# Node tiles of 32 instead of 64, hi and lo selection columns in one matmul, two product banks, in a two-layer graph kernel on one core

## The chip, the core and the metric

One Trainium2 core runs the whole program in one launch. Its engines work side by side and meet at semaphores: TensorE (PE, with weight loads as PEld), VectorE (DVE), ScalarE (ACT), GpSimd (POOL) and SyncE (SP, here only DMA issue). The metric is the device time of the core in microseconds (us), as the median of several runs. One further run is taken with the profiler; its rows are what this text reads.

## What is computed

```python
h = jnp.maximum(_layernorm(x, axis=-1), 0.0)
# layer 0: relational, 32 relations, 8 bases
weight = jnp.einsum('rb,bio->rio', w_comp, bases)
h_rel = jnp.einsum('ni,rio->rno', h, weight)
msg = h_rel[etype, src] * norm
x = x + jax.ops.segment_sum(msg, dst, num_segments=n_nodes) + h_bias
# layer 1: degree-normalised
h = jnp.maximum(_layernorm(x, axis=-1), 0.0)
deg = segment_sum(ones, row); dis = rsqrt(deg); norm = dis[row] * dis[col]
x = x + relu(segment_sum(norm[:, None] * (h @ W.T + b)[row], col))
```

There are 1250 nodes with 512 features and 40,000 edges, sorted by their target `dst`. The targets are uneven: node numbers go as the square of a uniform draw, so low numbers have far more edges.

## The kernel before, in words

**Layer 0 is turned around.** For a tile of target nodes the kernel first sums, for each of the 8 bases, the source rows weighted by `w_comp[etype] * edge weight`, and then multiplies these sums by the bases. A tile has `TN` = 64 nodes; there are `NTI` = 20 tiles, and two of them make one row block of up to 128 nodes (`PAIR`, `PORDER`), of which there are `NT` = 10.

**Slots.** The edges of a tile are padded to slots of 128: `SLOTS` per tile, `SL` = 335 in all. For each slot POOL gathers 128 table rows by an indirect DMA (`gather`, L654) into a ring of `UN` = 8 buffers. A slot touches only a window of `w` = `WIN` nodes of its tile (6 to 13), beginning at a number that is read from `slots` (`slot_windows`).

**Selections.** DVE makes, for batches of up to four slots in a ring of `SRING` = 3, the matrix of 8 x `w` weights of each edge (`select`: L1078 mask, L1080 `oh_ad` for the counts, L1084 `sel`). Each weight is kept as a high and a low half-precision part, side by side in memory (`sel_parts`, last index). The gathered row likewise has a high and a low part.

**Edge matmuls (`edges`, L1429).** For each of the four feature parts f there are three matmuls of 8 x `w` columns into bank f (0 to 3): high row by low weight, high row by high weight, low row by high weight. One more (L1432) counts edges into bank 4 and signals `s_used`, which frees the gather buffer and the selection buffer.

**Flush of a tile.** After its last slot, ACT copies the four banks as high parts into `zt` or its twin in `room_b` (L765), DVE writes the low parts (L1162) and copies the counts (L1165 to L1168), and ACT writes zeros over the five banks (L715, `clear`), signalling `s_zero`. The next tile's first edge matmul waits for all five zeros. Every edge matmul then accumulates (`start=False`).

**Products (`product`, L1446).** A row block's 96 matmuls of 512 columns (8 bases x 4 parts x 3) go into bank 5. They are dealt out between the slots by `place_products`, a planner with fixed costs: it keeps 26 (`RESERVE`, `FREE`) for the place right behind a tile's last slot, and puts one to four behind other slots. The first product of a block waits for the block's flushes (`s_lo`) and until DVE has read the product of the block before (`s_x1`, L1215, `layer1`). Of the 960 products, block 8's last 26 stand behind slot 329 and block 9's 96 behind the last slot.

**Order.** Each engine walks the same list of steps (`STEPS[s]` after slot s): flush, `own` (degrees), types and look (edge weights of later slots), base splits (`bsplit`, L1198 on DVE and L781 on ACT), `x1`, `turn` and `proj` (layer 1's row work). Within an engine the order is fixed.

**Setup.** DVE compares each edge's tile number with every tile (L878, 20 one-hots of 125x320), PE adds these up (L1308, 16 matmuls of 400 columns), and DVE reads the counts (L903) to find where each slot begins; POOL then loads the slots' records (L631). Behind L903 stand on DVE eight of the ten layer norm statistics, and behind those the table rows that the gathers read.

**End.** After block 9's products comes layer 1's aggregation (`gcn`, L1517), with all ten row blocks.

## Time and profile before

| | us |
|---|---|
| median of 3 runs (lowest, highest) | 676.65 (675.55, 684.24) |
| the profiled execution | 674.14 |
| its span | 672.1 |
| PE busy | 527.8 (79%) |
| DVE busy | 318.4 (47%) |
| POOL busy | 337.3 (50%) |
| ACT busy | 204.1 (30%) |

The span is what the rows below lie in; 2.0 us of the profiled execution lie around it. A PE row's busy time contains the pipeline's depth, so matmuls that follow each other are timed here by the distance of their starts. The clock column (PEclk) is the granted TensorE clock, 1.00 for 2.4 GHz and 0.50 for 1.2 GHz.

### The profile page before, as it was taken

Reading aid. Unit: us, or ns where it says so; the run is one execution under the profiler, and the core shown is the slowest. Engines: PE = TensorE matmul, PEld = TensorE weight load, DVE = VectorE, ACT = ScalarE, POOL = GpSimd, SP = SyncE. Lnnn points to the kernel's source line nnn. Section 1 sums busy time; section 2 is a strip of 40 time slices with the busy share of each in tenths; the row PEclk is TensorE's granted clock in tenths of the full one; section 3 lists DMA queues with packets and bytes.
Section 4 is the critical chain, followed back from the end, with each engine's and each line's share of the span. In section 5 each row is a group of like instructions: output and inputs, shape, how many; then the busy total and the mean of one; then the engine's idle time right before and its main releaser. Section 6 shows DMA issues by size and latency. Waiting matters only on the chain.

```text
span 672.1 us, 16643 instructions
## 1 busy us (share of the span) xinstructions
PE 527.8 (79%) x6328; PEld 346.4 (52%) x6328; DVE 318.4 (47%) x891; ACT 204.1 (30%) x377; POOL 337.3 (50%) x426
## 2 busy tenths in 40 slices
PE   2323434589899899898998987989989966887997
PEld 1212433455666556565665654666656655444443
DVE  8993058755454436545456444445442211462121
ACT  3545256643142133321434304304300000451021
POOL 2106418755765757656647564576577777100000
PEclk9555557789999999999999998999989955789999
DMA  9649955556676866856858666668578878221133
GB/s 291 202 161 388 414 171 145 155 143 175 187 223 178 265 204 191 258 167 197 239 155 265 199 177 209 177 198 259 160 237 252 237 239 237 82 58 38 49 85 71
DMA packets 43607, 130.01 MB, mean 193 GB/s; under 512 B 8912, under 2 KB 9537, under 8 KB 43463
## 3 DMA queue, kind: packets, MB, share of 16 engines
q0 software_dynamic: 27040, 99.60, 50.1%
q1 hardware_dynamic: 15004, 27.08, 12.3%
q10 hardware_dynamic: 1482, 2.18, 1.0%
q8 instruction: 61, 1.00, 0.6%
q14 instruction: 20, 0.16, 0.1%
HBM read 120.39 MB, written 11.00 MB: 195 GB/s over the span
## 4 chain that ended last, share of the span: by engine, by line
PE 58%; DMA 7%; DVE 6%; POOL 4%; issue 4%; ACT 2%; DVEq 0%; ACTq 0%
PE PS L1446 28%; PE PS L1429 16%; DMA gath<-rows_layer,srcs 7%; PE PS L1517 7%; PE PS L1466 4%; POOL gath L654 4%; PE PS L1432 1%; PE PS L1341 1%; PE PS L1455 1%; DVE x_t L1215 1%; DVE room_b L1162 1%; PE PS L1349 1%; DVE x_t L1212 0%; DVE w1t L1203 0%; ACT w1t L786 0%
## 5 line engine op out<-in xcount | busy, mean ns | idle before, releaser
L654 POOL DMA_INDIRECT gath<-rows_layer,srcs x335 | 330.7, 987 | 221.5 <-PE PS L1432 127.0
L1429 PE MATMUL PS<-sel,gath 128*128 128x48 f16 (+7 forms) x4020 | 226.0, 212 | 53.3 <-DMA gath<-rows_layer,srcs 33.4
L1429 PEld LDWEIGHTS PS<-sel,gath 128*128 128x128 f16 x4020 | 200.8, 105 | 112.4 <-issue 70.2
L1446 PE MATMUL PS<-room_b,zt 128*128 128x512 f16 x480 | 130.7, 389 | 12.6 <-DVE room_b L1198 7.5
L1446 PE MATMUL PS<-room_b 128*128 128x512 f16 (+1 forms) x480 | 126.6, 387 | 11.1 <-DVE x_t L1215 7.9
L712 ACT CAST val<-val_f 128x64 f16<-128x64 f32 x42 | 11.1, 265 | 206.0 <-DVE val_f L1028 197.3
L1446 PEld LDWEIGHTS PS<-room_b 128*128 128x128 f16 (+1 forms) x480 | 47.3, 105 | 49.2 <-issue 10.8
L1446 PEld LDWEIGHTS PS<-room_b,zt 128*128 128x128 f16 x480 | 43.2, 100 | 49.6 <-issue 18.2
L1432 PE MATMUL PS<-oh_ad,gath 128*128 128x30 bf16 (+7 forms) x335 | 66.6, 199 | 0.1
L1078 DVE TENSOR_TENSOR PS<-PS,dloc 128x24 f32<-128x24 f32 (+12 forms) x92 | 18.1, 197 | 88.0 <-PE PS L1432 67.3
L715 ACT COPY PS<-zeros 128x512 f32<-128x512 f32 x105 | 56.5, 616 | 1.1 <-DVE zt L1162 1.1
L1021 DVE TENSOR_SCALAR oh_t<-PS,rel 128x256 bf16<-128x256 f32 x42 | 20.3, 483 | 53.4 <-PE PS L1341 50.0
L1084 DVE TENSOR_TENSOR sel<-PS,val 128x192 f32<-128x192 f32 (+12 forms) x92 | 38.5, 418 | 0.0
L765 ACT ACTIVATE room_b<-PS 128x512 f16<-128x512 f32 x40 | 20.7, 602 | 58.5 <-PE PS L1432 58.5
L1517 PE MATMUL PS<-zt,room_c 128*128 128x512 f16 (+1 forms) x160 | 37.9, 392 | 0.0
L1432 PEld LDWEIGHTS PS<-oh_ad,gath 128*128 128x128 bf16 x335 | 35.3, 105 | 0.6 <-issue 0.2
L1162 DVE SCALAR_TENSOR_TENSOR room_b<-PS,room_b 128x512 f16<-128x512 f32 x40 | 24.8, 683 | 14.3 <-ACT room_b L765 14.3
L1162 DVE SCALAR_TENSOR_TENSOR zt<-PS,zt 128x512 f16<-128x512 f32 x40 | 24.8, 684 | 12.0 <-ACT zt L765 12.0
L1080 DVE TENSOR_TENSOR oh_ad<-PS,code 128x120 bf16<-128x120 f32 (+12 forms) x92 | 29.2, 318 | 0.0
L1466 PE MATMUL PS<-w1t,hT_t 128*128 128x512 f16 (+1 forms) x120 | 28.0, 383 | 0.3 <-DVE hT_t L1230 0.3
L1517 PEld LDWEIGHTS PS<-zt,room_c 128*128 128x128 f16 (+1 forms) x160 | 16.7, 105 | 19.3 <-issue 1.8
L765 ACT ACTIVATE zt<-PS 128x512 f16<-128x512 f32 x40 | 20.6, 600 | 19.1 <-PE PS L1432 19.1
(198 smaller groups left out, 416.8 us busy)
## 6 DMA issues: line engine op xcount, KB each, us to landing
room_b<-in_L_gnn_bases_dram SPq DMA_DIRECT2D x8, 1024.0 KB, 9.4
gath<-rows_layer,srcs POOLq DMA_INDIRECT x335
x_base<-in_x_dram SPq DMA_DIRECT2D x1, 2500.0 KB, 37.9
x_t<-x_base SPq DMA_DIRECT2D x19, 128.0 KB, 4.0
u_t<-in_x_dram SPq DMA_DIRECT2D x9, 256.0 KB, 6.1
x_layer<-x_t SPq DMA_DIRECT2D x18, 128.0 KB
u_t<-x_layer SPq DMA_DIRECT2D x18, 128.0 KB, 2.7
out_dram<-u_t SPq DMA_DIRECT2D x18, 128.0 KB
```

Source lines behind the costliest of these rows:

```text
L654: pool.indirect_dma_start(out=gath[:, s % UN, :], out_offset=None, in_=tab0_d[:, :], in_offset=bass.IndirectOffsetOnAxis(ap=srcs[:, s:s + ...
L715: a.copy(PS[:, bank, :], zeros[:, 0:1].to_broadcast([P, D])).then_inc(done, 1)
L765: a.activation(zt[q % 2][:, 0, f, :, TN * h:TN * (h + 1)], zbank(f), ACT.Copy, scale=ZDOWN).then_inc(s_hi, 1)
L1021: v.tensor_scalar(oh_t[:, k % 2, :, :].rearrange("p j e -> p (j e)"), PS[:, MB, 0:VB // 4 * P], rel[:, :], None, ALU.is_equal).then_inc(s_ ...
L1080: v.tensor_tensor(oh_ad[:, there, 0:k, 0:HA * w], iota_n[:, 0:HA * w].unsqueeze(1).to_broadcast([P, k, HA * w]), code[:, s:s + k].unsqueez ...
L1084: v.tensor_tensor(sel[:, there, 0:k, 0:NB * w].rearrange("p k (b d) -> p k b d", b=NB), mask.unsqueeze(2).to_broadcast([P, k, NB, w]), val ...
L1162: v.scalar_tensor_tensor(lo, zbank(f), ZDOWN, hi, ALU.mult, ALU.subtract).then_inc(s_lo, 1)
L1429: mm(there, gath[:, s % UN, D * t + P * f:D * t + P * (f + 1)], sel_parts[:, here, k, 0:NB * w, u], start=False, stop=True, skip_group_che ...
L1432: mm(there, oh_r[:, s % UN, :], oh_ad[:, here, k, 0:HA * w], start=False, stop=True, skip_group_check=True).then_inc(s_used, 1)
L1446: last = mm(PS[0:r, PB, :], zt[q % 2][:, t, f, b, 0:r], base_hl[:, b, u, f, :], start=(m == 0), stop=(m == NM - 1))
L1466: last = mm(PS[0:r, MB, :], hT_t[:, s, f, 0:r], w1t[:, t, f, :], start=(f == s == t == 0), stop=(f == FT - 1 and s == 1))
L1517: return mm(PS[0:r, FBANK[j], :], there, u_part(i, t)[0:ROWS[i], :], start=first, stop=True, skip_group_check=not first)
```

## The change

Tiles become 32 nodes (`QN`), 40 of them, four to a row block; the slots become 352 and their windows 5 to 13 wide (2 in the last). The block order starts with block 2. Each bank f now holds two sums, u = 0 and 1, of 8 x 32 columns. One matmul of 16 x `w` columns multiplies the high row part by both weight parts side by side, and one of 8 x `w` adds the low row part by the high weight. The first slot of a tile begins the sums (`start=first`), so the zero writes go; it waits for bank f alone (`s_lo`), and for the count bank (`s_ci`). The flush is eight DVE operations of 256 columns instead of four of 512. Products go singly between the matmuls of the next slot (`wide`); the planner's constants become 12 and 13. Product banks alternate (5 and 7); the counting row and the masks move from bank 7 to SBUF. The setup has 39 one-hots and 32 count matmuls, and a new test (`hops`) on the distance of neighbouring windows. The case flag that this test enters leads, if set, to a general edge-by-edge branch, as before.

```diff
+    QN = 32
-    PORDER = [5, 4, 6, 9, 3, 7, 2, 8, 1, 0]
+    PORDER = [2, 5, 4, 6, 9, 3, 7, 8, 1, 0]
...
+        PBANK = [(PB, PB2)[q % 2] for q in range(NT)]
+        sums = PS[:, 0:FT, :].rearrange("p f (u b n) -> p f u b n", u=2, n=QN)
...
-            GATHER, LAND, FREE, READY, RESERVE, FIRST = 5.8, 12.0, 26.0, 15.0, 26, 34
+            GATHER, LAND, FREE, READY, RESERVE, FIRST = 5.8, 12.0, 12.0, 13.0, 12, 34
...
 flush, ACT
-                for f in range(FT):
-                    a.activation(zt[q % 2][:, 0, f, :, TN * h:TN * (h + 1)], zbank(f), ACT.Copy, scale=ZDOWN).then_inc(s_hi, 1)
-                for f in range(FT):
-                    act.wait_ge(s_lo, FT * r + f + 1)
-                    clear(f, s_zero)
-                act.wait_ge(s_ci, r + 1)
-                clear(CB, s_zero)
+                for h in range(2):
+                    for f in (2 * h, 2 * h + 1):
+                        a.activation(zt[q % 2][:, 0, f, :, to:to + QN], sums[:, f, 1, :, :], ACT.Copy, scale=ZDOWN).then_inc(s_hi, 1)
...
 flush, DVE
-                    dve.wait_ge(s_hi, FT * r + f + 1)
-                    v.scalar_tensor_tensor(lo, zbank(f), ZDOWN, hi, ALU.mult, ALU.subtract).then_inc(s_lo, 1)
+                    for f in range(2):
+                        dve.wait_ge(s_hi, FT * r + 2 * h + f + 1)
+                        if r or h:
+                            dve.wait_ge(s_lo, FT * r + 2 * h + f - 1)
+                        v.scalar_tensor_tensor(rest_t[:, f, :, :], main[:, f, :, :], ZDOWN, hi[:, f, :, :], ALU.mult,
+                                               ALU.subtract).then_inc(s_rest, 1)
+                    for f in range(2):
+                        dve.wait_ge(s_rest, FT * r + 2 * h + f + 1)
+                        v.scalar_tensor_tensor(lo[:, f, :, :], cross[:, f, :, :], ZDOWN, rest_t[:, f, :, :], ALU.mult,
+                                               ALU.add).then_inc(s_lo, 1)
...
 edges, PE
-                if s == S0[r]:
-                    pe.wait_ge(s_zero, (FT + 1) * (r + 1))
-                for f in range(FT):
-                    there = zbank(f)[:, :, bass.ds(at, w)]
-                    for t, u in ((0, 1), (0, 0), (1, 1)):
-                        mm(there, gath[:, s % UN, D * t + P * f:D * t + P * (f + 1)], sel_parts[:, here, k, 0:NB * w, u],
-                           start=False, stop=True, skip_group_check=True)
+                first = s == S0[r]
+                narrow = 2 * FT + 1
+                slack = [0] * narrow
+                if first:
+                    for j in range(len(wide)):
+                        slack[2 * (j % (FT + 1)) if j < 2 * (FT + 1) else 0] += 1
+                else:
+                    for j in range(len(wide)):
+                        slack[1 + j * (narrow - 1) // len(wide)] += 1
+                for f in range(FT):
+                    between(2 * f)
+                    if first and r:
+                        pe.wait_ge(s_lo, FT * (r - 1) + f + 1)
+                    there = sums[:, f, :, :, bass.ds(at, w)]
+                    mm(there, gath[:, s % UN, P * f:P * (f + 1)],
+                       sel_parts[:, here, k, 0:NB * w, :].rearrange("p c u -> p u c"), start=first, stop=True, skip_group_check=True)
+                    between(2 * f + 1)
+                    mm(there[:, 0, :, :], gath[:, s % UN, D + P * f:D + P * (f + 1)], sel_parts[:, here, k, 0:NB * w, 1],
+                       start=False, stop=True, skip_group_check=True)
...
 product, PE
-                    pe.wait_ge(s_lo, FT * (2 * q + 2))
+                    pe.wait_ge(s_lo, FT * (4 * q + 4))
...
-                    else:
-                        pe.wait_ge(s_x1, q)
+                    elif q > 1:
+                        pe.wait_ge(s_x1, q - 1)
...
 setup
-            for r, i in enumerate(TORDER):
-                v.tensor_scalar(oh_lt[:, r, :], ga, float(i), None, ALU.is_lt).then_inc(s_ohlt, 1)
+            for k, i in enumerate(i for i in TORDER if i):
+                v.tensor_scalar(oh_lt[:, k, :], ga, float(i), None, ALU.is_lt).then_inc(s_ohlt, 1)
...
+            link(v.tensor_tensor(hops[:, 0:SL], begin[:, 1:SL + 1], gap_max, ALU.subtract))
+            link(v.tensor_tensor(hops[:, 0:SL], hops[:, 0:SL], begin[:, 0:SL], ALU.is_gt))
+            v.reduce_sum(bad, same[:, 0:NSAME + SL + 1], AX.X).then_inc(s_have, 1)
```

How the order on the engines changes is shown at three places, first before and then after the change. The first is PE behind slot 48, which is in both programs the last slot of a tile: the count matmul of that slot, the products, the next tile's first slot.

```order
L1432 MATMUL PS<-oh_ad,gath 128x5x11
L1446 MATMUL PS<-room_b,zt 128x512 x26
L1429 ISA [waits s_zero,s_sel,s_gathered1]
L1429 MATMUL PS<-sel,gath 128x8x10 x3
L1429 ISA
L1429 MATMUL PS<-sel,gath 128x8x10 x3
```

```order
L1521 MATMUL PS<-room_b,zt 128x512 x2
L1499 ISA [waits s_lo]
L1499 MATMUL PS<-sel,gath 128x16x11
L1502 MATMUL PS<-sel,gath 128x8x11
L1521 MATMUL PS<-room_b,zt 128x512 x2
L1507 ISA [waits s_ci]
L1507 MATMUL PS<-oh_ad,gath 128x5x11
L1499 ISA [waits s_gathered2]
```

Where one wait for five cleared banks stood behind 26 products, there are now five waits, one ahead of each bank's matmuls, with four products ahead of the first and two ahead of each other; the piece shown is the last bank and the counts.

The second place is DVE at the same flush (L1162, now L1209 and L1213), with the selections around it.

```order
L1162 SCALAR_TENSOR_TENSOR room_b<-PS,room_b 128x8x64 [waits s_hi] x4
L1165 CAST c_i<-PS 128x320 [waits s_cst]
L1167 TENSOR_SCALAR c_i<-c_i 128x320 [waits s_ci]
L1168 TENSOR_SCALAR c_i<-c_i 128x320
L1078 TENSOR_TENSOR PS<-PS,dloc 128x4x10 [waits s_sel,s_used,s_val]
L1080 TENSOR_TENSOR oh_ad<-PS,code 128x4x50
L1084 TENSOR_TENSOR sel<-PS,val 128x4x80 [waits s_mask]
```

```order
L1120 TENSOR_TENSOR masks<-iota_n,dloc 128x4x10 [waits s_sel,s_used,s_val]
L1122 TENSOR_TENSOR oh_ad<-iota_n,code 128x4x50
L1126 TENSOR_TENSOR sel<-masks,val 128x4x80 [waits s_mask]
L1209 SCALAR_TENSOR_TENSOR u_t<-PS,room_b 128x256 [waits s_lo,s_hi] x2
L1213 SCALAR_TENSOR_TENSOR room_b<-PS,u_t 128x8x32 [waits s_rest] x2
L1209 SCALAR_TENSOR_TENSOR u_t<-PS,room_b 128x256 [waits s_lo,s_hi] x2
L1213 SCALAR_TENSOR_TENSOR room_b<-PS,u_t 128x8x32 [waits s_rest] x2
L1217 CAST c_i<-PS 128x160 [waits s_cst]
L1219 TENSOR_SCALAR c_i<-c_i 128x160 [waits s_ci]
```

The selection that waits for the tile's last slot stood behind the flush and stands now ahead of it (so it is at 20 of the 40 tiles), and the flush has eight operations in place of four.

The third place is DVE in the setup, from the edges' tile numbers to the operations behind the one-hots.

```order
L876 CAST zt<-zt 125x320 [waits s_link]
L878 TENSOR_SCALAR room_c<-zt 125x320 [waits s_link]
L878 TENSOR_SCALAR room_c<-zt 125x320 x19
L883 TENSOR_SCALAR w1t<-part_f 128x1 [waits s_iota]
L885 TENSOR_TENSOR w1t<-w1t 128x60 [waits s_link]
```

```order
L906 CAST zt<-zt 125x320 [waits s_link]
L908 TENSOR_SCALAR room_c<-zt 125x320 [waits s_link]
L908 TENSOR_SCALAR room_c<-zt 125x320 x38
L909 MEMSET w1t 128x40
L914 TENSOR_SCALAR w1t<-part_f 128x1 [waits s_iota]
L916 TENSOR_TENSOR val<-w1t 128x120 [waits s_link]
```

Nineteen more one-hots stand ahead of everything that follows on DVE, and the small tables behind them are twice as wide.

## Rows read from the trace of the kernel before

**Rows 1.** The page: busy time, share of the span, instructions of each engine
```profile
PE 527.8 (79%) x6328; PEld 346.4 (52%) x6328; DVE 318.4 (47%) x891; ACT 204.1 (30%) x377; POOL 337.3 (50%) x426
```

**Rows 2.** Stretches: length, busy (instructions) of PE, PEld, DVE, ACT, POOL, clock, DMA
```profile
99.00:141.00 42.00, 22.63 (x338) 19.21 (x336) 31.30 (x53) 21.63 (x22) 33.79 (x22) 0.68 0.54 149
146.90:485.50 338.60, 311.19 (x4072) 205.40 (x4071) 170.03 (x475) 101.78 (x218) 207.96 (x219) 0.99 0.69 204
485.50:530.00 44.50, 41.19 (x660) 27.23 (x659) 14.88 (x51) 2.65 (x7) 33.21 (x35) 0.96 0.78 232
530.00:591.00 61.00, 44.16 (x600) 32.83 (x597) 16.98 (x55) 8.79 (x19) 33.08 (x35) 0.64 0.62 184
```

**Rows 3.** Waits of PE, 141 to 485 us: total, times, longest
```profile
PE PS L1446 <- DVE x_t L1215: 12.3, 7, 2.4
PE PS L1455 <- DVE val_f L1028: 5.5, 2, 4.4
```

**Rows 4.** Timeline, all engines, around a flush: start, busy, engine, line [idle before]
```profile
162.79 5.78 PE L1446 MATMUL PS<-room_b,zt 128*128 128x512 f16 x26
162.99 2.07 ACT L765 ACTIVATE room_b<-PS 128x512 f16<-128x512 f32 x4 [1.83 <-PE PS L1432]
163.62 2.49 DVE L1162 SCALAR_TENSOR_TENSOR room_b<-PS,room_b 128x512 f16<-128x512 f32 x4 [2.19 <-ACT room_b L765]
...
166.02 0.48 DVE L1165 CAST c_i<-PS 128x320 int32<-128x320 f32 x1
...
167.02 0.20 DVE L1078 TENSOR_TENSOR PS<-PS,dloc 128x40 f32<-128x40 f32 x1
...
167.40 0.48 DVE L1084 TENSOR_TENSOR sel<-PS,val 128x320 f32<-128x320 f32 x1
...
168.40 0.60 PE L1429 MATMUL PS<-sel,gath 128*128 128x80 f16 x12
```

**Rows 5.** PE timeline: slots of 104 and of 48 columns at full clock
```profile
477.54 0.76 PE L1429 MATMUL PS<-sel,gath 128*128 128x104 f16 x12
478.13 0.20 PE L1432 MATMUL PS<-oh_ad,gath 128*128 128x65 bf16 x1
...
486.08 0.46 PE L1429 MATMUL PS<-sel,gath 128*128 128x48 f16 x12
486.38 0.18 PE L1432 MATMUL PS<-oh_ad,gath 128*128 128x30 bf16 x1
```

**Rows 6.** POOL timeline: two gathers that follow each other
```profile
540.17 0.95 POOL L654 DMA_INDIRECT gath<-rows_layer,srcs  x1 [0.30 <-issue]
541.42 0.94 POOL L654 DMA_INDIRECT gath<-rows_layer,srcs  x1 [0.30 <-PE PS L1432]
```

**Rows 7.** Setup: DVE one-hots, count read; PE's count matmuls; first gather
```profile
6.88 3.14 DVE L878 TENSOR_SCALAR room_c<-zt 125x320 bf16<-125x320 bf16 x20
14.48 0.57 DVE L903 TENSOR_REDUCE w1t<-PS 128x20 f32<-128x400 f32 x1 [1.11 <-PE PS L1308]
13.03 0.94 PEld L1308 LDWEIGHTS PS<-room_c,ones 125*128 125x128 bf16 x6 [0.15 <-issue]
51.91 0.94 POOL L654 DMA_INDIRECT gath<-rows_layer,srcs  x1 [30.54 <-issue]
```

**Rows 8.** PE timeline: half clock, and the wait for the cleared banks
```profile
109.93 1.14 PE L1429 MATMUL PS<-sel,gath 128*128 128x88 f16 x12
110.86 0.26 PE L1432 MATMUL PS<-oh_ad,gath 128*128 128x55 bf16 x1
119.53 0.98 PE L1429 MATMUL PS<-sel,gath 128*128 128x80 f16 x12 [8.40 <-ACT PS L715]
```

**Rows 9.** PE timeline: products behind slot 329, the last edge matmul, block 9's products
```profile
571.22 8.21 PE L1446 MATMUL PS<-room_b,zt 128*128 128x512 f16 x26
...
589.81 0.20 PE L1432 MATMUL PS<-oh_ad,gath 128*128 128x65 bf16 x1
593.22 22.61 PE L1446 MATMUL PS<-room_b 128*98 128x512 f16 x96 [3.21 <-DVE room_b L1162]
```

200 lines of the change are left out of this document (123 added, 77 removed).

## The prediction

> **What bounds the kernel now.** Read first the busy times of the page [rows 1]: PE is busy for 79% of the span and no other engine for more than half. Then the table of stretches [rows 2], for the share is an average over stages with different limits. From 146.9 to 485.5 us (slots 38 to 256) PE is busy for 311.2 of 338.6 us at full clock, 92%; POOL is busy for 208 us. From 530 us on PE is busy for 44 of 61 us, at a mean clock of 0.64. There POOL sets the pace: two gathers start 1.25 us apart [rows 6], with nothing between them but POOL's own 0.30 us. So the main stage belongs to PE, and the tail, tile 18's 73 slots, to the gathers. Before both lies the setup, a chain through DVE up to the first gather at 51.91 us [rows 7], and then the stretch 99 to 141 us, in which DVE is busy for 31.3 of 42 us with the base splits.
>
> Third, the flush [rows 4]. The 26 products begin at 162.79 and the next tile's edges at 168.40, so a product takes 5.61/26 = 0.216 us; meanwhile ACT copies, DVE subtracts, ACT clears. PE does not idle: the flush is covered. What PE does wait for is the single product bank, 12.3 us in 7 times [rows 3], and once 5.5 us for edge weights.
>
> **Edge matmuls.** Twelve matmuls of 104 columns take 478.13 - 477.54 = 0.59 us, from their start to that of the count matmul, and twelve of 48 take 0.30 [rows 5]. That is 49 and 25 ns for one; the 56 columns between them cost 24 ns, 0.43 ns a column, the full clock's rate. So a matmul here is its columns plus about 5 ns, and merging two into one of twice the width saves 5 ns. A slot has as many columns as before (4 x 24 x w) and four matmuls fewer: 0.02 us saved, 236 slots by 0.02 = 5 us (slots 36 to 271, the same stage). But 15 slots more stand in that stage, at 0.45 us each with the counts, 7 us. Together +2. Nearly a wash.
>
> **Products.** The planner puts 727 of them in that stage instead of 747: -20 x 0.216 = -4.3 us, given back in the tail, where POOL hides it.
>
> **Product banks.** With two of them the wait of [rows 3] goes: -12.3 us. Next late there would be the low parts of the next block, and those are waited for tile by tile below.
>
> **Flush waits.** This is the large term. Take ACT's first copy as time 0. PE's last count matmul was issued 0.2 before (162.79 against 162.99). DVE's first operation began at 0.63, so a copy of 512 columns takes 0.60. On DVE 320 columns take 0.48, and four of 512 take 2.49 in all [rows 4]. Taking one column at 1.04 ns, an operation of 512 lasts 0.68 and the next starts 0.60 later; one of 256 would last 0.41 and the next start 0.33 later. For ACT's 256 columns I take 0.41, between 0.30 (all by columns) and 0.60 (none). Then bank 0's `rest` runs 0.44 to 0.85, bank 1's `rest` from 0.77, bank 0's low part 1.10 to 1.51, bank 1's until 1.84. The next pair repeats that: bank 2 is free at 2.86, bank 3 at 3.19, the counts at 3.42.
>
> PE has twelve products, 2.6 us, spread: four, then two ahead of each wait. It reaches bank 0 at -0.2 + 4 x 0.216 = 0.66 and waits until 1.54: 0.88. Two edge matmuls and two products are 0.55, so bank 1 is reached at 2.09 (free), bank 2 at 2.64 (wait 0.22), bank 3 at 3.41 and the counts at 3.96 (both free). Sum 1.1 us. At half the tiles DVE first makes a selection that waits for the same last slot: from 167.02 to 167.80 (the start of the last operation plus what it blocks) [rows 4], 0.8 us, which moves DVE's start from 0.44 to 0.83: sum 1.5. I take the mean, 1.3. Slots 36 to 271 have 31 flushes: +40 us. Before, 16 flushes there cost nothing, under a cover of 5.6 us. The bounds: 0.3 a tile if ACT and DVE are 0.03 us per 256 columns quicker at each of the chain's steps and no selection is in the way (+9), and 2.2 if DVE, whose load in this stage rises from 170 us by 31 x 3.3 - 16 x 3.6 = 45 to some 215 of 360, has one more operation in the way each time (+68).
>
> The zero writes on ACT that go lay under the products or beside DVE's chain: nothing, except ahead of the first product (below).
>
> **Setup.** Twenty one-hots take 3.14 us [rows 7], so 19 more take 3.0 on DVE, and PE waits for the last. PE's 16 count matmuls become 32. The last six of them load weights 0.16 apart [rows 7], at full clock; 16 more are 2.6 us. DVE reads the counts in three pieces, 780 columns instead of 400: +0.6. Eight statistics, and with them the table, wait behind that. Up to there 6.2. The test on windows adds four single-partition operations over 352 or 690 columns, by [rows 4]'s column price 1.5 us. Sum +7.7, until the first gather. The base loads and squares wait for the same table writes and move too. If the count matmuls ran under the half clock the sum is 11.
>
> **From the first gather to slot 36.** Before, PE stood 8.4 us at one flush [rows 8], behind base splits on ACT. After, four flushes instead of two lie ahead of slot 34, none with products for cover, and DVE pays 4 x 3.3 - 2 x 3.6 = +6 us beside its splits, in a stretch where it was busy for three quarters [rows 2]. The clears' part of the 8.4 goes. I take +4, between 0 and +9.
>
> **Tail.** Before, slot 256 ended at 485.5 and slot 329 at 571.2 [rows 2, 9], 85.7 us for 73 slots: 65 gathers by 1.25 (eight were ahead) are 81, and the landing. After, slots 272 to 345 are 74: +1.3. Then 12 products instead of 26 (8.0 us, 571.22 to the 330th slot, mostly at half clock) is -4, but a tile of one slot more stands last and brings one more flush with no cover: +4. Sum +2, rounded up for the flush behind slot 323. The end from block 9's products on, 593.22 [rows 9], keeps its form.
>
> **Sum.** 7.7 + 4 + (2 - 4.3 - 12.3 + 40) + 2 = +39. The profiled execution, 674.1, becomes 713; the median of the runs shown lies 2.5 above it and the lowest 1.4, so I say 713, and not 715.
>
> **Rivals.** *The flush stays covered.* Waits of 0.3 us a tile make the main stage 25.4 - 31 = -6 instead of +25, and the time 713 - 31 = 682, within 2%. For it speaks that PE has 2.6 us of products against a chain of 3.4, near enough that small errors count. Against: the first bank waits for three operations in a row, and only four products lie ahead. Chance 0.16.
>
> *The banks never make PE wait, and the first 36 slots do not move.* This is the case on the other side. Its place is the first bank of each tile, its price 40 + 4, its point the moment when ACT's copy and three DVE operations end within 0.86 us of the last slot: 713 - 44 = 669, not slower. The rows give 1.54 for it, so the chance is 0.11, of which 0.06 for under 663, where merging also saves more than 5 ns a pair. That would be if weight loads and not columns set the pace; the 25 against 49 ns of [rows 5] speak against it.
>
> *The clock falls in the main stage.* At half clock twelve matmuls of 88 columns and the counts take from 109.93 to 110.86 and on, 0.93 us [rows 8]; at full clock by the price above 0.51. In 146.9 to 485.5 us the clock was 0.99 with PE busy for 92%; after, it would be busy for some 86%, with an idle of one microsecond every ten. If a sixth of the stage's 363 us ran at half clock, its 60 us would hold 30 us of work less: 743. The full clock held over 485 to 530 us at 93% busy and was lost behind 530 us at 72% [rows 2]; 86% lies nearer the first. Chance 0.12. The Trainium skill has a rule of this kind (TensorE: Matmul & The Clock Gate, section A second HAM failure mode: psum-queue depth-cycling): frequent short idles between groups of matmuls, as banks are cycled, can make the clock swing between its levels. Here the trace of before has hardly any such idles, so it neither bears this out nor denies it.
>
> *The change does not do what it says.* The new test could set the flag and send everything through the general edge-by-edge branch, to a time far outside any range given here. Chance 0.01; the test compares neighbouring windows that overlap by construction on these edges.
>
> **How the numbers follow.** The forecast's own case (waits of 0.8 to 2.2 a tile, the start between 0 and +9, the setup between 5 and 11) reaches from 693 to 738, its terms not all at their ends together, and has 0.60. With 0.16 for 682, 0.11 for 669, 0.12 for 743 and 0.01 for the branch, slower by over 2% (above 690) is 0.60 + 0.12 + 0.01 and a part of the second, 0.75 in all; within 2% is 0.18, faster 0.07. Two per cent is about what a measurement of this kernel can tell from no change. The range of 8 in 10 reaches to 681 below, and to 743 above.
>
> **What would show it.** First gather near 59.6 us; slot 36 near 153; PE waits for L1213 in most tiles, some 35 to 45 us in all, the first bank's by far the longest; no wait of PE for the product bank; slot 271's end near 520. Wrong would be a wait for the low parts under 0.5 us a tile, a clock under 0.95 between 155 and 515 us, or a slot of edges 0.1 us shorter than before at equal windows.

## The result, and the profile after

The changed kernel takes 736.9 us (median of 10 runs, 733.1 to 738.9) against 676.6 us (median of 10, 671.5 to 684.2) of the kernel before: a ratio of 1.088, 95% interval 1.084 to 1.092. It is 60 us slower; 39 were forecast. Its profiled span is 734.6 us, 62.5 more than before.

The page's busy times, to lay beside [rows 1]:

```profile
PE 540.3 (74%) x5185; PEld 336.0 (46%) x5185; DVE 399.3 (54%) x1267; ACT 163.6 (22%) x394; POOL 360.3 (49%) x602
```

PE has more to do by 12 us only; its share fell from 79% to 74%. So most of the time went into PE's waiting. The stretches of after, with the columns of [rows 2]: up to slot 36, slots 36 to 271 (one stage with the old slots 36 to 256), the gather-bound tail, and the end:

```profile
99.00:162.60 63.60, 33.23 (x311) 24.84 (x308) 47.85 (x121) 22.84 (x37) 36.99 (x26) 0.62 0.47 131
162.60:540.30 377.70, 326.46 (x3372) 205.03 (x3370) 225.42 (x740) 74.23 (x236) 223.22 (x234) 0.99 0.67 193
540.30:651.70 111.40, 83.22 (x988) 53.35 (x985) 42.25 (x147) 11.74 (x35) 70.47 (x75) 0.92 0.71 209
651.70:734.60 82.90, 70.76 (x313) 35.02 (x313) 22.50 (x48) 16.42 (x32) 0.00 (x0) 0.94 0.23 60
```

The same stage of before, cut at the same events:

```profile
140.10:479.90 339.80, 312.39 (x4098) 206.25 (x4095) 170.51 (x476) 101.88 (x218) 208.44 (x220) 0.99 0.69 203
```

PE was busy for 92% of the main stage before and 86% after, at the same clock of 0.99; DVE rose from 171 to 225 us (forecast: some 215). The milestones, each the start of a slot's count matmul except the first:

| | before | after | longer by | forecast |
|---|---|---|---|---|
| first gather | 51.9 | 64.1 | 12.2 | 7.7 |
| from there to slot 36 | 88.2 | 98.5 | 10.3 | 4 |
| slot 36 to 256 (271) | 339.8 | 377.7 | 37.9 | 25.4 |
| to the last slot | 109.9 | 111.4 | 1.5 | 2 |
| behind it, to the end of the span | 82.3 | 82.9 | 0.6 | 0 |

**What PE waits for in the main stage**, after (the answer to [rows 3]; total, times, longest):

```profile
PE PS L1499 <- DVE room_b L1213: 20.6, 15, 3.5
PE PS L1499 <- DVE zt L1213: 18.0, 15, 2.2
PE PS L1499 <- DMA gath<-rows_layer,srcs: 5.4, 8, 1.8
PE PS L1548 <- DVE w1t L1255: 1.3, 3, 0.5
PE PS L1499 <- issue: 1.3, 5, 0.5
```

L1213 makes a low part, so the two first rows are the flush waits, one for each row part buffer: 38.6 us in 30. The waits for the product bank of [rows 3], 12.3 us, are gone.

**One flush after**, beside that of [rows 4]. PE, from slot 48's count matmul to the next slot:

```profile
183.78 0.20 PE L1507 MATMUL PS<-oh_ad,gath 128*128 128x55 bf16 x1
183.81 1.03 PE L1521 MATMUL PS<-room_b,zt 128*128 128x512 f16 x4
186.18 0.26 PE L1499 MATMUL PS<-sel,gath 128*128 128x176 f16 x1 [1.34 <-DVE room_b L1213]
...
186.75 0.25 PE L1499 MATMUL PS<-sel,gath 128*128 128x176 f16 x1
...
187.41 0.25 PE L1499 MATMUL PS<-sel,gath 128*128 128x176 f16 x1
...
188.54 0.19 PE L1507 MATMUL PS<-oh_ad,gath 128*128 128x55 bf16 x1
```

DVE in the same time (ACT's four copies began at 184.01):

```profile
184.47 0.49 DVE L1126 TENSOR_TENSOR sel<-masks,val 128x320 f32<-128x320 f32 x1
184.87 0.75 DVE L1209 SCALAR_TENSOR_TENSOR u_t<-PS,room_b 128x256 f32<-128x256 f32 x2
185.53 0.75 DVE L1213 SCALAR_TENSOR_TENSOR room_b<-PS,u_t 128x256 f16<-128x256 f32 x2
186.19 0.75 DVE L1209 SCALAR_TENSOR_TENSOR u_t<-PS,room_b 128x256 f32<-128x256 f32 x2
186.85 0.75 DVE L1213 SCALAR_TENSOR_TENSOR room_b<-PS,u_t 128x256 f16<-128x256 f32 x2
187.51 0.32 DVE L1217 CAST c_i<-PS 128x160 int32<-128x160 f32 x1
```

Four products end their issue at 184.7; the first low part starts at 185.53, behind a selection and two `rest` operations, and its bank is used 0.65 us later, at 186.18. The counts are read at 187.51. From count matmul to count matmul this flush takes 4.76 us. Twelve products (12 x 0.216 = 2.6) and the slot's edges (0.45) are 3.05.

**An account of the stage.** Add up the distances from each slot's count matmul to the next one's, separately for the distances that hold a flush and its products and for all others. A clean flush is one with no other matmuls among its products. The count starts with slot 37, so the sums lie 1.1 us under the stage's lengths above.

| main stage | flushes | us in them | clean flush, median | other slots | us in them | sum |
|---|---|---|---|---|---|---|
| before | 15 | 101.7 | 6.16 (26 products) | 204 | 237.0 | 338.7 |
| after | 30 | 150.3 | 4.72 (12 products) | 204 | 226.3 | 376.6 |

A clean flush of before is 26 x 0.216 + 0.48 = 6.1 us of matmuls: nothing is lost in it. A clean one of after loses 4.72 - 3.05 = 1.7 us. All thirty together lose 150.3 - 30 x 3.05 = 59 us, and the fifteen of before 101.7 - 15 x 6.1 = 10 us. So the flushes cost 48.6 us more, and the other slots give 10.7 back, the product bank's waits among them. (Of the forecast's 31 and 16 flushes one each lies at the stage's edge and in neither count.)

The thirty flushes are of three kinds, by what DVE still does when the tile's last slot is through and the first `rest` could start:

| ahead of the flush on DVE | flushes | us in them | lost in each | forecast for this kind |
|---|---|---|---|---|
| nothing | 7 | 29.8 | 1.2 | 1.1 |
| a selection | 17 | 81.4 | 1.7 | 1.5 |
| layer 1's row work (slots 61, 88, 157, 186, 216, 249) | 6 | 39.1 | 3.5 | only in the upper bound of 2.2 a tile |

In the third kind ACT is late too. Behind slot 216, whose count matmul starts at 454.94, ACT still normalises a row block, and its first copy starts 2.8 us after that matmul instead of 0.2:

```profile
457.05 0.81 ACT L825 ACTIVATE h_t<-x_t,nmr,rstd 128x512 f32<-128x512 f32 x1 [0.43 <-DVE nmr L1275]
457.77 1.18 ACT L800 ACTIVATE room_b<-PS 128x256 f16<-128x256 f32 x4
```

**Theories for the experiments.** Theory 1, of the prediction: the loss is the flush chain (ACT's copy, eight DVE operations) under too few products, in the main stage, and the same uncovered in the first slots. Rivals: the number of slots and matmuls; the order on DVE; early base splits ahead of the flushes; GpSimd's fills in the setup.

### The profile page after: what moved, and what is told of

The parts are those of the page before. It is cut to its first block, busy times and chain, and to the rows that moved or that the text cites. A ratio compares the mean times of both kernels' runs of the same rounds, so it can differ in the third digit from the quotient of the medians.

```text
span 734.6 us, 15220 instructions
## 1 busy us (share of the span) xinstructions
PE 540.3 (74%) x5185; PEld 336.0 (46%) x5185; DVE 399.3 (54%) x1267; ACT 163.6 (22%) x394; POOL 360.3 (49%) x602
## 4 chain that ended last, share of the span: by engine, by line
PE 49%; DVE 10%; DMA 9%; issue 6%; ACT 2%; POOL 2%; DVEq 0%; ACTq 0%
PE PS L1521 21%; PE PS L1499 11%; DMA gath<-rows_layer,srcs 9%; PE PS L1597 6%; PE PS L1502 4%; PE PS L1541 4%; DVE u_t L1209 3%; POOL gath L689 2%; DVE room_b L1213 1%; DVE sel L1126 1%; PE PS L1507 1%; DVE x_t L1267 1%; DVE zt L1213 1%; DVE stats L1269 1%; PE PS L1394 1%
## 5 line engine op out<-in xcount | busy, mean ns | idle before, releaser
L1499 PE MATMUL PS<-sel,gath 128*128 128x80 f16 (+8 forms) x1408 | 270.9, 245 | 126.4 <-DVE zt L1213 56.4
L1499 PEld LDWEIGHTS PS<-sel,gath 128*128 128x128 f16 x1408 | 141.4, 104 | 243.6 <-issue 175.2
L1502 PE MATMUL PS<-sel,gath 128*128 128x40 f16 (+8 forms) x1408 | 222.4, 210 | 0.0
L1521 PE MATMUL PS<-room_b,zt 128*128 128x512 f16 x480 | 165.2, 396 | 6.8 <-DVE room_b L1250 4.4
L1521 PE MATMUL PS<-room_b 128*128 128x512 f16 (+1 forms) x480 | 152.6, 394 | 3.9 <-DVE room_b L1213 3.8
L1502 PEld LDWEIGHTS PS<-sel,gath 128*128 128x128 f16 x1408 | 144.7, 104 | 11.7 <-issue 3.1
L1507 PE MATMUL PS<-oh_ad,gath 128*128 128x25 bf16 (+8 forms) x352 | 68.4, 194 | 0.0
L1126 DVE TENSOR_TENSOR sel<-masks,val 128x192 f32<-128x192 f32 (+14 forms) x107 | 41.8, 391 | 0.0
L749 ACT CAST val<-val_f 128x64 f16<-128x64 f32 x44 | 11.6, 263 | 129.7 <-DVE val_f L1070 129.7
L1597 PE MATMUL PS<-zt,room_c 128*128 128x512 f16 (+1 forms) x160 | 37.9, 392 | 0.0
L1209 DVE SCALAR_TENSOR_TENSOR u_t<-PS,room_b 128x256 f32<-128x256 f32 x80 | 30.0, 418 | 8.3 <-ACT room_b L800 8.3
L1209 DVE SCALAR_TENSOR_TENSOR u_t<-PS,zt 128x256 f32<-128x256 f32 x80 | 30.0, 418 | 6.6 <-ACT zt L800 6.6
L1122 DVE TENSOR_TENSOR oh_ad<-iota_n,code 128x120 bf16<-128x120 f32 (+14 forms) x107 | 32.4, 303 | 0.6 <-issue 0.6
```

Source lines behind the costliest of these rows:

```text
L1122: v.tensor_tensor(oh_ad[:, there, 0:k, 0:HA * w], iota_n[:, 0:HA * w].unsqueeze(1).to_broadcast([P, k, HA * w]), code[:, s:s + k].unsqueez ...
L1126: v.tensor_tensor(sel[:, there, 0:k, 0:NB * w].rearrange("p k (b d) -> p k b d", b=NB), mask.unsqueeze(2).to_broadcast([P, k, NB, w]), val ...
L1209: v.scalar_tensor_tensor(rest_t[:, f, :, :], main[:, f, :, :], ZDOWN, hi[:, f, :, :], ALU.mult, ALU.subtract).then_inc(s_rest, 1)
L1499: mm(there, gath[:, s % UN, P * f:P * (f + 1)], sel_parts[:, here, k, 0:NB * w, :].rearrange("p c u -> p u c"), start=first, stop=True, sk ...
L1502: mm(there[:, 0, :, :], gath[:, s % UN, D + P * f:D + P * (f + 1)], sel_parts[:, here, k, 0:NB * w, 1], start=False, stop=True, skip_group ...
L1507: mm(tile_counts[:, :, bass.ds(at, w)], oh_r[:, s % UN, :], oh_ad[:, here, k, 0:HA * w], start=first, stop=True, skip_group_check=True).th ...
```

## The experiments

**More products for a flush (a_more).**

```diff
-            GATHER, LAND, FREE, READY, RESERVE, FIRST = 5.8, 12.0, 12.0, 13.0, 12, 34
+            GATHER, LAND, FREE, READY, RESERVE, FIRST = 5.8, 12.0, 20.0, 13.0, 20, 34
```

> The changed kernel with one edit in the planner of the products: FREE and RESERVE 20 for 12, so that 20 products stand by at a flush and fewer beside the other slots; same work, same wait chain. Theory 1, the flush chain has too little work laid over it: a tile's last slot to the last of the five banks is 3.4 us (4.0 with a selection ahead), twelve products and a slot's edges are 3.1 us with the edges themselves waiting in between, twenty are 4.4 + 0.45. The waits of the edge matmuls for L1213, 38.6 us between slots 36 and 271 (15 us where the twelve stood ahead of bank 0), fall under 8 us, and the time to 708 to 720. Theory 2: the chain is only where TensorE's surplus shows, the slots are fed by the gathers (POOL busy 223 of 378 us) and those need products between slots to be covered: waits for gath grow by what the flush gives back, the time stays at 733 or more.

707.3 us, ratio 1.045 (1.035 to 1.054): 30 us of the 60 are back. PE's waits in the main stage now begin so, and no edge matmul waits for L1213 in it:

```profile
PE PS L1499 <- DMA gath<-rows_layer,srcs: 3.4, 5, 1.2
PE PS L1530 <- DVE oh_t L1063: 3.2, 3, 1.3
PE PS L1548 <- DVE w1t L1255: 2.6, 3, 0.9
PE PS L1402 <- DVE hT_t L1282: 1.9, 3, 0.8
```

```profile
164.90:512.60 347.70, 325.81 (x3384) 213.38 (x3382) 223.86 (x740) 74.53 (x235) 223.47 (x233) 0.99 0.71 208
```

The stage falls from 377.7 to 347.7 us with PE busy as long as before the edit (326 us) and the same chain on DVE. A clean flush with 20 products takes 4.86 us, and 20 x 0.216 + 0.45 is 4.8: next to nothing is lost in it. Over all thirty, 15 us are lost where 59 were. The gathers do not take the gain. Theory 1 holds for the main stage: about half of the whole loss hangs on the 12 in the planner's line.

**The same twelve products, all ahead of bank 0 (a_ahead).**

```diff
-                        slack[2 * (j % (FT + 1)) if j < 2 * (FT + 1) else 0] += 1
+                        slack[0] += 1
```

> The changed kernel with one edit on TensorE: the products kept for a flush all stand ahead of the next tile's first edge matmul, where they were spread two by two between the banks (four ahead of bank 0). Theory 1, the flush chain: after a tile's last slot bank 0 is ready 1.54 us later, bank 1 after 1.84, bank 2 after 2.86, bank 3 after 3.19 and the counts after 3.42; twelve products of 0.22 us ahead cover 2.6 us of that at once, so only the ends of banks 3 and the counts stick out, some 0.3 to 0.5 us, and 0.4 more where a selection stands ahead on VectorE. Waits of the edge matmuls for L1213 between slots 36 and 271 fall from 38.6 us to 15 or less, and the time from 737 to about 713 (705 to 720). Theory 2, the loss lies in the number of slots and matmuls, or in TensorE's clock, and the waits only show where the engine happens to be ahead: the waits move to the gathers, the time stays within 4 us of 737.

728.4 us, ratio 1.077 (1.072 to 1.083): 8.5 us back, where 24 were expected. Waits in the main stage:

```profile
PE PS L1499 <- DVE room_b L1213: 9.2, 16, 1.4
PE PS L1499 <- DVE zt L1213: 6.0, 11, 0.7
PE PS L1499 <- issue: 5.7, 11, 0.7
```

The wait for the low parts fell to 15 us, as theory 1 had it, but the time did not follow. By the account above the flushes took 130.6 us (19.7 less; median 4.18), while the other slots took 240.9 (14.6 more), 13 of it in the two slots right behind each flush, 7.2 and 5.7 us. The waits named "issue" are part of that. With products between the banks, PE waits at the first bank and has its later instructions ready; with none there it seems to be short of instructions right behind. That last sentence is argued, not shown. What is shown: a wait that falls in the table of waits by 23 us gave 5 us of the stage (372.6 for 377.7).

**The flush ahead of the selection on DVE (a_sel).**

```diff
             for s in range(VEND):
+                for kind, k in STEPS[s]:
+                    if kind == "flush":
+                        flush(k)
                 while (sent < len(BATCHES) and BATCHES[sent][0] <= s + 8
...
                 for kind, k in STEPS[s]:
-                    if kind == "flush":
-                        flush(k)
-                    elif kind == "own":
+                    if kind == "own":
```

> The changed kernel with one edit on VectorE: where a tile's last slot both releases a selection and starts a flush, the flush now comes first. Theory 1: the selection delays every bank by about 0.4 us where it stands ahead, at some 17 of the 31 flushes of the main stage and at four early ones, so the waits for L1213 fall by 6 to 8 us and the time to about 730 (727 to 733). Theory 2: the selection is late for the next slots instead (TensorE waits for L1126), or the flush is bound by ScalarE's copies and not by VectorE's queue: within 3 us of 737.

726.6 us, ratio 1.072 (1.068 to 1.077): 10 us back, a little more than theory 1's 6 to 8. The waits for L1213 fall from 38.6 to 30.1 us and the flushes from 150.3 to 140.2 us, the clean one from 4.72 to 4.32; the other slots nearly stay (228.1). The 17 flushes that had a selection ahead now take about as long as those that had nothing. The six behind row work take 36.7 us, little less than before the edit (39.1). No selection was waited for in the stage.

**Both (a_last).** The edits of a_more and a_sel.

> The changed kernel with two edits together: 20 products kept for a flush (707.3 alone) and the flush ahead of the selection on VectorE (726.6 alone, 10 less). Theory 1: both take from the same wait, the 38.6 us of the main stage, and 20 products already cover it; the order can only give the early flushes some 2 us: 703 to 707. Theory 2: the order gives something of its own (selections no longer late behind TensorE), the gains add: 695 to 699.

705.3 us, ratio 1.036 (1.032 to 1.041), within 2 us of a_more alone. The two gains do not add: both are taken from one wait. This is what theory 1 says: once the products cover the chain, the order on DVE costs too little for these runs to tell.

**Three matmuls a bank again (a_three).**

```diff
-                    mm(there, gath[:, s % UN, P * f:P * (f + 1)],
-                       sel_parts[:, here, k, 0:NB * w, :].rearrange("p c u -> p u c"), start=first, stop=True, skip_group_check=True)
+                    for u in range(2):
+                        mm(there[:, u, :, :], gath[:, s % UN, P * f:P * (f + 1)], sel_parts[:, here, k, 0:NB * w, u],
+                           start=first and u == 0, stop=True, skip_group_check=True)
```

> The changed kernel with the merge undone: three matmuls a bank as before (high rows by each selection part, low rows by the high part), into the same places, tiles still of 32 nodes. Theory 1: a matmul costs its columns plus some 5 ns, so two of 2w columns or three of w columns a bank differ by about 0.02 us a slot, 5 us over 352 slots at most, most of it in the waits of the flushes anyway: 737 to 742, the slots' own spacing 0.454 to 0.48 us. Theory 2: the merge is what carries the change, and without it the time rises by more than 8 us.

795.7 us, ratio 1.171 (1.167 to 1.176): 59 us slower than the changed kernel. Neither theory had this size. The reason is seen in the order of PE's instructions for one bank, first of the changed kernel, then of this one:

```
 L1499 ISA
 L1499 MATMUL PS<-sel,gath 128x16x8
 L1502 MATMUL PS<-sel,gath 128x8x8
```

```
 L1500 ISA
 L1500 MATMUL PS<-sel,gath 128x8x9
 L1500 ISA
 L1500 MATMUL PS<-sel,gath 128x8x9
 L1503 MATMUL PS<-sel,gath 128x8x9
```

Each address in PSUM that comes from a register has an instruction of its own ahead of the matmul, here called an address instruction. The kernel before sent its three matmuls to one address; with two sums side by side they have two, and a slot has nine such instructions, with the one of the count matmul, instead of five. The trace has them one by one: 1675 in the kernel before (335 slots of five), 1760 in the changed kernel (352 of five) and 3168 here (352 of nine). PE's timeline of a_three, a slot of windows of 6 with one product in it:

```profile
303.27 0.33 PE L1500 MATMUL PS<-sel,gath 128*128 128x48 f16 x2
303.44 0.38 PE L1522 MATMUL PS<-room_b,zt 128*128 128x512 f16 x1
303.65 0.19 PE L1503 MATMUL PS<-sel,gath 128*128 128x48 f16 x1
303.68 0.22 PE L1500 MATMUL PS<-sel,gath 128*128 128x48 f16 x2
303.74 0.19 PE L1503 MATMUL PS<-sel,gath 128*128 128x48 f16 x1
303.77 0.48 PE L1500 MATMUL PS<-sel,gath 128*128 128x48 f16 x2
304.09 0.19 PE L1503 MATMUL PS<-sel,gath 128*128 128x48 f16 x1
304.17 0.32 PE L1500 MATMUL PS<-sel,gath 128*128 128x48 f16 x2
304.33 0.19 PE L1503 MATMUL PS<-sel,gath 128*128 128x48 f16 x1
304.42 0.19 PE L1508 MATMUL PS<-oh_ad,gath 128*128 128x30 bf16 x1
```

Behind a product, three matmuls of 48 columns take 0.09 us (303.65 to 303.74). Once the product's cover is used up, a bank takes 0.35 and 0.24 us (303.74 to 304.09 to 304.33), and PE waits for nothing that the table of waits would name. A slot with one product takes 1.29 us (median) instead of 0.78, the other 204 slots 278.4 us instead of 226.3. So this run does not price the merge alone. It adds four matmuls and four address instructions a slot, on average 59 us / (352 x 4) = 42 ns for a pair. The kernel before helps to tell the two apart. Its slots have 13 matmuls, as here, but five address instructions, as in the changed kernel, and with one product they take 0.76 us. So the 0.5 us come with the address instructions, some 0.13 us for each of the four, and not with the four matmuls. (The two kernels differ in more than that, so this is a comparison and not a test.) A second product adds nothing here: the slot takes 1.25 us with two. Between products PE's slots are set by its instructions and not by its columns.

The same reading of the other kernels gives the price of a slot that I had taken from columns: with one product 0.76 us before and 0.78 after, with none 0.64 in a_more; edges and counts are 0.45.

**The fills of the setup on GpSimd begin later (a_fill).**

```diff
+            pool.wait_ge(s_ident, 1)
             for r, i in enumerate(TORDER):
...
                 g.memset(start_v[:, r:r + 1], float(S0[r]))
```

> The changed kernel with one edit on GpSimd: its 240 small fills of the setup begin only after VectorE has made the identity. Theory 1: VectorE's first conversion of the running numbers took 5.58 us for 3.00 before because more fills lie beside it; without any beside it, it takes under 1 us, and the first gather comes 2 to 5 us earlier than 64.1, the time at 732 to 735. Theory 2: the conversion is long for another reason, or the fills are then what the records wait for: the first gather stays or comes later, the time 737 or more.

736.1 us, ratio 1.089 (1.085 to 1.093): no change. Of DVE's setup, first after, then a_fill:

```profile
L893 DVE CAST w1t<-zt 128x128 f32<-128x128 int32 x1 | 5.6, 5583 | 0.0
L899 DVE TENSOR_SCALAR zt<-w1t,part_f 64x128 bf16<-64x128 f32 x4 | 1.1, 281 | 0.1
```

```profile
L900 DVE TENSOR_SCALAR zt<-w1t,part_f 64x128 bf16<-64x128 f32 x4 | 6.4, 1600 | 0.1
1.37 0.21 DVE L894 CAST w1t<-zt 128x128 f32<-128x128 int32 x1
```

The conversion takes 0.21 us without fills beside it, and the stall of some 5 us moved to the next operation that lay beside them. The delay is the fills', and starting them later moved it along the same chain, not off it.

**More fills in the kernel before (b_fill).**

```diff
-                last = g.memset(win_c[:, S0[r]:S0[r] + SLOTS[r] if r + 1 < NTI else SLV], float(WIN[r]))
+                end = S0[r] + SLOTS[r] if r + 1 < NTI else SLV
+                for at in range(4):
+                    g.memset(win_c[:, S0[r] + at:S0[r] + at + 1], float(WIN[r]))
+                last = g.memset(win_c[:, S0[r] + 4:end], float(WIN[r]))
```

> The kernel before with 80 more fills of one column and 128 partitions on GpSimd in the setup (160 for 80; the same values as before end up in the same places). Theory 1: VectorE's first conversion of the running numbers lasts as long as GpSimd's fills of 128 partitions run, 33 ns each: 3.00 us becomes 5.6 to 5.8, the first gather moves from 51.9 to 54.5, and the time from 676.6 to 678 to 680. Theory 2: the conversion of 5.58 us in the changed kernel has another reason (other operands, the one-partition fills): it stays at 3.0 and so does the first gather.

```profile
L866 DVE CAST w1t<-zt 128x128 f32<-128x128 int32 x1 | 5.6, 5596 | 0.0
```

Eighty fills more made the conversion 5.60 us long instead of 3.00, as theory 1 said, and the first gather came at 55.2. But the time did not follow: 677.2 us, ratio 0.998 (0.995 to 1.002), no more than 1 us longer. In the two profiled executions the 3.3 us last to the end (spans of 675.9 and 672.1), but the one of before lies 2.5 us under its median. So the mechanism is shown, and its price in the end is not: it may be under what single profiles of this kernel differ by.

**Base splits behind the early flushes (a_base).**

```diff
-            STEPS[BS_AT + 5 * n // 2].append(("bsplit", n))
+            STEPS[(14, 15, 19, 20, 24, 25, 29, 30)[n]].append(("bsplit", n))
```

> The changed kernel with one edit: the eight splits of the base matrices stand at slots 14, 15, 19, 20, 24, 25, 29 and 30, right behind the flushes of slots 18, 23 and 28, for 15, 17, 20, 22, 25, 27, 30 and 32, where pairs of them (2.35 us each on VectorE, 1.95 us on ScalarE) stood ahead of these flushes. Theory 1: the early flushes wait 7.4 and 8.4 us, for a chain of 3.4 us alone, since splits stand ahead; the time from the first gather to slot 36 falls from 98.5 by 5 to 10 us, and the whole from 737 by as much. Theory 2: VectorE and ScalarE have the same total to do before slot 36 and are the bound there (the split's end only moves): within 3 us of 737.

734.7 us, ratio 1.090 (1.082 to 1.097), not to be told from no change. From count matmul 0 to 36 it took 90.1 us against 90.3. The early flushes do not gain by the order; theory 2.

**Two product banks alone, on the kernel before (b_banks).**

```diff
+        PBANK = [(PB, PB2)[q % 2] for q in range(NT)]
-                    else:
-                        pe.wait_ge(s_x1, q)
+                    elif q > 1:
+                        pe.wait_ge(s_x1, q - 1)
-                        begin = max(begin, t_ready[q], t_last + 16.0)
+                        begin = max(begin, t_ready[q])
```

> The kernel before with one part of the change alone: two product banks taken in turn, with the running numbers and masks moved out of the eighth bank into SBUF, and the planner free to begin a tile's products without the pause of 16. Theory 1: the 12.3 us in 7 waits for x_t (L1215) in the main stage go, nothing replaces them, and 676.6 becomes 664 to 668. Theory 2: the products had to wait for the gathers or for the next tile anyway, and the wait goes elsewhere (flush, gathers): within 4 us of 676.6.

667.4 us, ratio 0.986 (0.982 to 0.990): 9 us faster than the kernel before. The waits of [rows 3] for x_t are gone, and what stands in their place is small:

```profile
PE PS L1431 <- DMA gath<-rows_layer,srcs: 5.6, 7, 1.9
PE PS L1457 <- DVE val_f L1030: 4.2, 1, 4.2
PE PS L1431 <- DVE sel L1086: 2.8, 1, 2.8
```

Where the 9 us arise is less sure. In the profiled executions the main stage is 336.5 us for 339.8, but that of b_banks lies 3.1 us above its median and that of before 2.5 below. In b_full (below), profiled 0.9 us under its median, the stage is 332.0.

**Sums begun anew alone, on the kernel before (b_anew).**

```diff
...
-                if s == S0[r]:
-                    pe.wait_ge(s_zero, (FT + 1) * (r + 1))
+                first = s == S0[r]
                 for f in range(FT):
+                    if first and r:
+                        pe.wait_ge(s_lo, FT * (r - 1) + f + 1)
...
-                           start=False, stop=True, skip_group_check=True)
+                           start=first and (t, u) == (0, 1), stop=True, skip_group_check=True)
```

> The kernel before with one part of the change alone: a tile's sums begin anew with its first matmul (start), each bank is waited for singly, and ScalarE's five clears at each flush are gone. Tiles stay 64 nodes wide, three matmuls a bank. It leaves out the setup's test that the windows of a tile cover it. Theory 1: the flushes of the main stage lie beside 26 products before and after, so nothing changes there; the two early flushes lose the clears (8.4 us waited for the last one at 110 to 120 us) and give back 2 to 5 us: 672 to 675. Theory 2: freeing ScalarE of 100 copies speeds all its later work too: under 670.

676.8 us, ratio 1.001 (0.997 to 1.005): nothing, a miss of both theories. ACT's work in the main stage fell from 102 to 65 us, and nobody had waited for it there. The two early flushes did gain. Their waits, 5.0 us for a selection and the 8.4 us for the clears of [rows 8], became 7.9 us for the low parts, and their distances fell from 15.6 to 11.6 us together. But slot 36 came only 0.9 us earlier after the first count matmul, and the time did not change.

**Both on the kernel before (b_both), and with the test of coverage (b_full).**

> The kernel before with the two parts that the earlier runs and this call try singly: two product banks (667.4 alone) and sums begun anew with single waits; 64-node tiles, no test of coverage. Theory 1: the gains lie in different stretches (waits for x_t in the main stage, early flushes) and add up: 662 to 667. Theory 2: TensorE only runs earlier into the gathers: 667 or more.

664.3 us, ratio 0.981 (0.974 to 0.988).

> The kernel before with two product banks and sums begun anew (664.3 in an earlier run), and now with the setup's test that each tile's windows cover it, so that it holds for any input as the kernel before does: 40 fills of one partition and four short operations on one row more. Theory 1: the test costs 1 to 2 us ahead of the first gather or none: 664 to 667, a gain of 1.5 to 2 per cent over the kernel before. Theory 2: the fills stand ahead of the records' gather on GpSimd or the test ahead of the flag: 668 or more.

665.5 us, ratio 0.981 (0.977 to 0.984). It takes the edits of b_banks and b_anew and adds the changed kernel's test on neighbouring windows. It leaves nothing out, and it is faster than both kernels: by some 2% than the one before (1.6 to 2.3), by 10% than the changed one. Its interval and those of b_banks and b_both overlap, so only the product banks' part of the gain is shown.

## Why the prediction was right, and where its numbers were not

**The sum.** The changed kernel's 737 us lie in the range of 681 to 743, near its upper end; its profiled execution took 23 us more than the 713 forecast for it. By the milestones 12.5 of these 23 arise in the main stage, 6.3 ahead of slot 36 and 4.5 in the setup. The last two terms each came out above the bounds given for them (10.3 us for at most 9, 12.2 for at most 11). The range held because it had room for the main stage.

**The main stage.** The mechanism and its place were right: PE waits for L1213 at 30 flushes, 38.6 us where 35 to 45 were named, no wait for the product bank, a clock of 0.99. But the term was short: the flushes lose 49 us more than before and not 40. With 49 the prediction's own terms (2 - 4.3 - 12.3 + 49) give 34 for the 37.9 measured.

The mis-sized step is what stands on DVE ahead of a flush. The working took a selection at half the flushes, 1.1 or 1.5 us and 1.3 in the mean, and left layer 1's row work to the upper bound. By the table of kinds above, row work stands ahead of six flushes of the thirty and costs 3.5 us at each, 13 us more than six times 1.3, and a selection stands ahead of 17 of the other 24. Against that the flushes of before lose 10 us, which the working had at nothing. A smaller error lies at the chain's end. The working let PE start a bank when DVE's operation ends; the first low part of the timeline above, begun at 185.53, ended near 185.95, and PE began at 186.18, 0.23 us later. That is most of the step from 1.1 and 1.5 to 1.2 and 1.7. The table of waits does not show all of a loss: at this flush its row has 1.34 us, while 1.50 pass from the end of the fourth product's issue to bank 0, and bank 2 comes 0.1 late with no row at all.

**Edge matmuls.** "Columns plus about 5 ns", +2 in all, was right in what it priced: matmul starts lie 0.075 us (wide) and 0.037 us (narrow) apart, 0.454 us for a slot's edges against 0.48. (These are of a slot with windows of 9.) The step that 15 slots cost 0.45 us each was wrong by its unit. A slot costs 0.64 us even without a product (a_more). By luck this error did not come to bear on the sum: flushes and other slots divide so that 204 others stand on both sides.

**Product banks.** -12.3 us forecast, and -9 us measured alone (b_banks), with the waits for gathers up from 3.8 to 5.6 us. The 5.5 us for edge weights are two waits in [rows 3], and not one as the working has it; after the change 0.6 us of them are left, a gain that no term had.

**The setup.** +7.7 forecast, +12.2 seen in the profile. Step by step, after:

```profile
9.34 6.05 DVE L908 TENSOR_SCALAR room_c<-zt 125x320 bf16<-125x320 bf16 x39
15.45 8.09 PE L1361 MATMUL PS<-room_c,ones 125*128 125x400 bf16 x32 [15.45 <-DVE room_c L908]
23.65 1.10 DVE L939 TENSOR_REDUCE w1t<-PS 128x20 f32<-128x400 f32 x3 [4.59 <-PE PS L1361]
27.40 1.11 POOL L666 DMA_INDIRECT w1t<-edge_records,w1t  x1 [17.59 <-DVE w1t L948]
64.08 1.30 POOL L689 DMA_INDIRECT gath<-rows_layer,srcs  x1 [33.07 <-issue]
```

The one-hots start 2.5 us later (9.34 against 6.88 [rows 7]): GpSimd's fills, which the working left out. They take 2.9 more, as forecast. The count matmuls take 0.25 us each in the mean, not 0.16 as the last six of [rows 7] had it: 3.8 more from the one-hots' end to the reduction (23.65 against 14.48), not 2.6. They go at two paces. Seventeen starts lie some 0.33 us apart and the other fourteen 0.16; before, it was nine and six. The factor of two is that of the clock's two levels, but the clock column reads 1.00 for both paces, so the reason is not shown. From the reduction to the records it takes 0.5 more, as forecast, and the way from the records to the first gather is 2.5 longer, not 1.5. b_fill warns that a later first gather in the profile is not by itself later time.

**To slot 36.** +4 forecast, between 0 and +9; +10.3 measured. The first tile ends at slot 9 and waits 13.5 us, and ACT shows for what:

```profile
85.03 0.22 PE L1507 MATMUL PS<-oh_ad,gath 128*128 128x40 bf16 x1
98.72 0.28 PE L1499 MATMUL PS<-sel,gath 128*128 128x128 f16 x1 [13.46 <-DVE zt L1213]
```

```profile
92.21 1.91 ACT L763 ACTIVATE val<-room_b 128x2048 bf16<-128x2048 f32 x1 [5.36 <-DMA room_b<-in_L_gnn_bases_dram]
96.35 1.19 ACT L800 ACTIVATE zt<-PS 128x256 f16<-128x256 f32 x4
```

ACT stands at the squares of the bases, which wait for their loads, and the flush is behind it. The kernel before had the same stop at the next slots' types, 12.6 us, so this is moved and not new. What is new are the flushes: slots 9, 18, 23, 28 and 35 for 12 and 24. PE waits 7.9, 8.9 and 6.9 us at the next three, where it waited 5.0 and 8.4 before, and 0.5 at slot 35, whose 4.9 us are mostly products. The fifth lies just ahead of slot 36, while the kernel before has its third at slot 37, under products; from the first gather to slot 48 the difference is 8.9. The step that failed counted four and priced DVE's extra 6 us, less the clears, instead of PE's stops. In b_anew the clears gave back 0.9 us up to slot 36. How to win back the 23 us that are lost up to slot 36 stays open: neither a_base nor a_fill did it.

**The tail** was right: +1.5 for +2.

**The rivals.** The flush did not stay covered, and the general branch was not taken. The clock did not fall: 0.99 at 86% busy, with a wait of 0.7 to 3.5 us at every flush, one flush in every 12.6 us. That speaks against the rule weighed in the prediction (the Trainium skill, TensorE: Matmul & The Clock Gate, section A second HAM failure mode: psum-queue depth-cycling) for waits of this kind.

## What to carry to other kernels

When tiles are halved, count the flushes and give each the work that its chain needs: here 3.4 us of chain against 2.6 us of products cost 30 us, and a number in the planner's line gave them back. Look also for what else can stand in the engine's queue when the chain is due: the six flushes behind row work lost twice what those behind a selection did. A line in the table of waits does not measure a gain: 23 us less of it gave 5 us of the stage in a_ahead, and 8.5 less gave 10 us at the flushes in a_sel. Compare the distances between repeated events, split into those with the wait and those without, before believing it. And try the parts of a bundle one by one: two product banks, alone, were the gain.

## What the runs showed of the hardware

A DVE operation of 128 partitions took 5.58 us beside 160 fills of GpSimd, 3.00 beside 80, 5.60 with 80 added, and 0.21 with none; most of the fills start 33 ns apart, and the DVE operation ends 0.1 us after the last of those of 128 partitions has, in all four kernels. The fills of one partition that follow do no harm (L899, 0.28 us each). The Trainium skill (SBUF — State Buffer, section Who interferes with whom) says that a DVE instruction in a mode that uses two ports shares a pair of them with GpSimd, and that whoever issues first has the pair for the whole instruction and blocks the other. The trace agrees that DVE is blocked, with one thing more: DVE did not get in between one fill and the next, for 5 us on end. No run here shows which mode the DVE operation was in.

A matmul whose place in PSUM comes from a new register value has an instruction ahead of it, and a slot of short matmuls is bound by such instructions where no long matmul covers them. With one product in the slot: 0.76 us with 13 matmuls and five of them (before), 0.78 with nine and five (after), 1.29 with 13 and nine (a_three). From these, an estimate of 0.13 us for each.

From the end of the DVE operation that makes a low part to the matmul that waits for it, 0.23 us passed (185.95 to 186.18).
